# A decoder layer on one core: self-attention regrouped from head pairs by token tile to four-head units by feature chunk, rotation by DMA, expert products four rows wide

### What is the reference?

```python
# x (8, 512, 512), ctx (8, 120, 512), all float32; 16 heads of 32
def attn(x):                      # causal, rotary
    q, k, v = heads(x @ Wq.T), heads(x @ Wk.T), heads(x @ Wv.T)
    q, k = rope(q), rope(k)       # t*cos + rot*sin, rot = pairs (-t[2i+1], t[2i])
    s = einsum('bhqd,bhkd->bhqk', q, k) / 32 + where(i >= j, 0, -1e4)
    return merge(softmax(s) @ v) @ Wo.T + bo
def xattn(ctx, x):                # 120 context tokens, masked j <= i
    q, k, v = heads(x @ Wq.T + bq), heads(ctx @ Wk.T + bk), heads(ctx @ Wv.T + bv)
    return merge(softmax(where(j <= i, q @ k.T * 32**-0.5, -inf)) @ v) @ Wo.T + bo
def ffn(x):                       # product-key experts and a gated MLP
    q = x @ Wq.T                  # 2 halves x 4 expert heads x 64
    sx, ix = top_k(sim with keys, half 0, 8); sy, iy = top_k(..., half 1, 8)
    scores, pk = top_k(all 64 sums, 8); indices = (ix*128 + iy)[pk]    # of 8192
    w = silu(x . down_embed[indices]) * softmax(scores)   # 32 rows a token
    mlp = silu(x @ Wg.T) * (x @ Wu.T) @ Wd.T              # 2048 wide
    return mlp + sum(w * up_embed[indices])
x = layernorm(x + attn(x)); x = layernorm(x + xattn(ctx, x)); x = layernorm(x + ffn(x))
```

### Which lines change?

Self-attention is regrouped: a unit is one token tile of one feature chunk, which is four heads, each in its own 32 rows of the array; there are 16 units instead of 32, and all four PSUM banks of the scores belong to one unit. The query and key projections of the later chunks, and the first parts of the output projection, stand between units. The rotation matmul goes: VectorE multiplies the projection once by a signed sine and once by the cosine, and a pair of DMAs exchanges even and odd partitions. Cross-attention has four units of four heads with all token tiles. In ten of the 16 expert units the product for four gathered rows is one VectorE instruction and ScalarE forms the sums; nine instead of eight units run beside the MLP. The last expert row is gathered like any other, so its separate handling goes. The diff, cut to its core:

```diff
-PAIRS = H // 2
-SELF_UNITS = TT * PAIRS
-CROSS_UNITS = TT * 2
-UNITS = SELF_UNITS + CROSS_UNITS
+GROUP = 4
+TILE_ORDER = (3, 2, 1, 0)
+SELF_UNITS = CC * TT
+UNITS = SELF_UNITS + CC
+SPREADS = 2 * CC
 
...
+NOW_STEPS = NOW_UNITS * WIDE_STEPS
 NOW = NOW_UNITS * TOPK
-MLP_STEPS = [12] * 2 + [13] * 8 + [10, 6]
+ALL_STEPS = WIDE * WIDE_STEPS + (EUNITS - WIDE) * NARROW_STEPS
+MLP_STEPS = [4, 8] + [9] * 8 + [8, 7]
 assert len(MLP_STEPS) == CHUNKS - TT and sum(MLP_STEPS) == NOW_STEPS
 
-
-ROTATIONS = 2 * CC
-PLACES = ([9]
-          + [3] * 2 + [4] * 6 + [2]
-          + [0, 2, 2, 2, 2, 2, 2, 2]
-          + [1, 1, 1, 5, 0, 0, 1, 1]
...
-
-SELF_END = SELF_UNITS + 6
+START = (4, 3, 0, 7, 7, 5, 2)
+BESIDE_SELF = (2, 1, 2, 1, 2, 1, 2, 1, 2, 1, 2, 1, 3, 2, 2, 1)
+BESIDE_OUT = (2, 3, 2, 3)
+BESIDE_CROSS = (8, 0, 5, 5, 5, 5, 5, 5)
+BESIDE_LAST = (3, 3, 3, 8)
+PLACES = START + BESIDE_SELF + BESIDE_OUT + BESIDE_CROSS + BESIDE_LAST
+FIRST_SELF = len(START)
+FIRST_OUT = FIRST_SELF + SELF_UNITS
+FIRST_CROSS = FIRST_OUT + len(BESIDE_OUT)
...
+def heads_at_once(u):
+
+
+    return 1 if u >= SELF_UNITS or tile_of(u) >= 2 else 2
+
...
+            def swap(b, i):
+
+                sp.wait_ge(sined_ready, at(b, 2 * CC, i + 1))
+                for odd in range(2):
+                    sp.dma_start(swapped[1 - odd:P:2, i % 2, :], sined[odd:P:2, i % 2, :]).then_inc(swap_in[i % 2], 16)
 
...
-            def rotate_qk(b, i):
-                pe.wait_ge(qk0_ready, at(b, 8, i + 1))
...
-                mm(rot_banks[i % 2], lhsT=rotate[:, :], rhs=qk0[:, i % 2, :], start=True, stop=True).then_inc(rot_done, 1)
-
-            def project_v(b, t, h):
-
...
-            def self_scores(b, u):
-                t, p = divmod(u, PAIRS)
...
-                    pe.wait_ge(rope_ready, at(b, 8, 8))
-                    if earlier(b):
...
-                        pe.wait_ge(acc_taken, at(b, TT, 0))
-                if u >= 2:
-                    pe.wait_ge(p_ready, at(b, UNITS, u - 1))
-                for hh in range(2):
-                    r = 64 * (p % 2) + 32 * hh
-                    mm(S[u % 2][:, hh, 0:width], lhsT=qT[r:r + 32, p // 2, t * P:width],
-                       rhs=kT[r:r + 32, p // 2, 0:width], start=True, stop=False)
-                for hh in range(2):
-                    last = mm(S[u % 2][:, hh, t * P:width], lhsT=identh[:, :], rhs=maskh[:, :], start=False, stop=True)
-                last.then_inc(s_done, 1)
...
-                for k in range(t + 1):
-                    for hh in range(2):
-                        h = 2 * p + hh
-                        r = 64 * (p % 2) + 32 * hh
-                        last = mm(O[r:r + HD, (p // 2) * P:(p // 2 + 1) * P], lhsT=vtok[:, k, h * HD:(h + 1) * HD],
-                                  rhs=pT[:, u % 2, hh, k * P:(k + 1) * P], start=(k == 0), stop=(k == t))
-                last.then_inc(pv_done, 1)
...
+            def self_scores(b, u):
+                g, t = u // TT, tile_of(u)
...
+                        pe.wait_ge(const_ready, 1)
+                else:
+                    pe.wait_ge(p_ready, at(b, 2 * UNITS, 2 * u))
+                for hh in range(GROUP):
+                    r = HD * hh
+                    mm(S[:, hh, 0:width], lhsT=qT[r:r + HD, g, t * P:width], rhs=kT[r:r + HD, g, 0:width],
+                       start=True, stop=False)
+                for hh in range(GROUP):
+                    last = mm(S[:, hh, t * P:width], lhsT=identh[:, :], rhs=maskh[:, :], start=False, stop=True)
+                last.then_inc(s_done, 1)
...
+            def cross_scores(b, u):
+                g = u - SELF_UNITS
...
+                for hh in range(GROUP):
+                    mm(S[:, hh, 0:LKV], lhsT=identb[:, :], rhs=maskb[:, :], start=True, stop=False)
+                for t in range(TT):
+                    for hh in range(GROUP):
+                        r = HD * hh
+                        last = mm(S[:, hh, t * LKV:(t + 1) * LKV], lhsT=qT[r:r + HD, g, t * P:(t + 1) * P],
+                                  rhs=k2T[r:r + HD, g, :], start=(t > 0), stop=True)
...
+            def self_values(b, u):
+                g, t = u // TT, tile_of(u)
...
+                for k in range(t + 1):
+                    for hh in range(GROUP):
+                        h = GROUP * g + hh
+                        last = mm(O[HD * hh:HD * (hh + 1), t * P:(t + 1) * P], lhsT=vtok[:, k, h * HD:(h + 1) * HD],
+                                  rhs=pT[:, hh, k * P:(k + 1) * P], start=(k == 0), stop=(k == t))
+                last.then_inc(pv_done, 1)
...
+            def cross_values(b, u):
+                g = u - SELF_UNITS
...
+                    h = GROUP * g + hh
+                    last = mm(O[HD * hh:HD * (hh + 1), :], lhsT=v2[0:LKV, h * HD:(h + 1) * HD], rhs=pT[0:LKV, hh, :],
+                              start=True, stop=True)
+                last.then_inc(pv_done, 1)
...
-            def cross_values(b, v):
-                g = v % 2
...
-                for c in range(CC):
-                    for hh in range(2):
-                        if c == 0:
-                            pe.wait_ge(pt_ready, at(b, 2 * UNITS, 2 * u + hh + 1))
-                        r = 64 * g + 32 * hh
-                        h = 4 * c + 2 * g + hh
-                        last = mm(O[r:r + HD, c * P:(c + 1) * P], lhsT=v2[0:LKV, h * HD:(h + 1) * HD],
-                                  rhs=pT[0:LKV, v % 2, hh, c * P:(c + 1) * P], start=True, stop=True)
-                last.then_inc(pv_done, 1)
...
+            def beside_self(b, u):
+
+
+                g, i = divmod(u, TT)
+                if g < CC - 2 or (g == CC - 2 and i < 2):
+                    project_qk(b, 2 * g + 3 + i // 2, range(2) if i % 2 == 0 else range(2, CC))
+                if g == CC - 1 and i in (0, 2):
+                    project_out(b, 0, range(2) if i == 0 else range(2, 3))
+
...
-                for i in range(8):
-                    project_qk(b, i)
-                    if i == 1 and earlier(b):
-                        down(b - 1, CHUNKS - 1)
-                    if i >= 1:
-                        rotate_qk(b, i - 1)
...
-                    tile, stage = divmod(u - PAIRS, PAIRS)
-                    if u < SELF_UNITS:
-                        self_scores(b, u)
-                    if u in (1, 2):
-                        project_v(b, 2, u - 1)
-                    if u in (4, 5):
-                        project_v(b, 3, u - 4)
-                    if u == SELF_UNITS:
-                        self_values(b, u - 2)
...
-                project_fq(b, 2, 0)
-                project_fq(b, 3, 0)
-                turn_norm(b, TT + 3)
+                project_qk(b, 0)
+                project_qk(b, 1)
+                if earlier(b):
+                    down(b - 1, CHUNKS - 1)
+                for t in range(TT):
+                    project_v(b, t)
+                project_qk(b, 2)
+                for u in range(SELF_UNITS):
+                    if u >= 1:
+                        turn(b, u - 1, 0)
+                    self_scores(b, u)
+                    if u >= 1:
+                        turn(b, u - 1, 1)
+                    if u >= 1 and u % TT == 0:
+                        spread_sums(b, u // TT - 1)
+                        self_values(b, u - 1)
+                        beside_self(b, u)
+                    else:
+                        beside_self(b, u)
+                        if u >= 1:
+                            self_values(b, u - 1)
+                for half in range(2):
+                    turn(b, SELF_UNITS - 1, half)
+                project_k2(b)
+                spread_sums(b, CC - 1)
+                self_values(b, SELF_UNITS - 1)
+                project_out(b, 1, range(3))
+                project_out(b, 0, range(3, CC))
+                project_out(b, 1, range(3, CC))
+                project_out(b, 2)
+                project_out(b, 3)
+                turn_norm(b, 0)
+                turn_norm(b, 1)
+                pe.wait_ge(spread_ready, at(b, SPREADS, CC))
+                pe.wait_ge(xt_ready, at(b, 2 * TT, 2))
+                for j in range(2):
...
+            def expert_sums(b, q, half):
+
+
+                t, h = divmod(q, EH)
+                act.wait_ge(prod_ready, at(b, 2 * WIDE, 2 * q + half + 1))
+                for e in range(half * TOPK // 2, (half + 1) * TOPK // 2):
+                    row = rowsG[:, (q * TOPK + e) % SLOTS, 0:D]
+                    last = nc.scalar.activation(row, row, ACT.Identity,
+                                                accum_out=dots[:, t, h * TOPK + e:h * TOPK + e + 1])
+                last.then_inc(sums_ready, 1)
+
...
+                    n = turned_before(u) + half * (2 // at_once) + part
+                    act.wait_ge(t_done, at(b, TURNS, n + 1))
+                    if u >= 1 or earlier(b):
+                        act.wait_ge(pv_done, at(b, UNITS, u))
+                    hh = 2 * half + part
```

(188 more changed lines are left out.)

902 lines of the change are left out of this document (391 added, 511 removed), and 4 rows, old and new, of the table PLACES.

### What did one profiled run look like?

One profiled execution on the slowest core, in us unless ns is written; L12 is line 12 of the kernel. 1 busy time (PEld: TensorE's weight loads), 2 busy tenths in 40 slices (PEclk: granted clock), 3 DMA queues, 4 the chain that ended last, 5 costly groups with the idle time before them and its releaser, 6 DMA issues.

```text
span 3471.5 us, 51929 instructions
## 1 busy us (share of the span) xinstructions
PE 3243.3 (93%) x16032; PEld 1902.4 (55%) x16032; DVE 2778.2 (80%) x7335; ACT 1076.9 (31%) x3401; POOL 1334.2 (38%) x1189
## 2 busy tenths in 40 slices
PE   8999989999899999899998998989989999899986
PEld 4674456744566445654467544674456744567432
DVE  2449888798888988789787997879888798887974
ACT  2550045400553015520164102641035500454111
POOL 3004642146322563226521365214643056431464
PEclk9999999999999999999999999999999999999997
DMA  3016633266333663237522474225833167332654
GB/s 127 25 50 190 227 120 106 77 195 225 99 96 118 193 196 89 88 121 226 183 88 76 150 259 154 70 81 175 267 117 101 62 192 244 117 115 71 194 159 114
DMA packets 204328, 482.22 MB, mean 139 GB/s; under 512 B 87952, under 2 KB 89360, under 8 KB 201968
## 3 DMA queue, kind: packets, MB, share of 16 engines
q0 software_dynamic: 150016, 281.21, 26.8%
q1 hardware_dynamic: 54000, 197.29, 16.4%
HBM read 734.14 MB, written 8.39 MB: 214 GB/s over the span
## 4 chain that ended last, share of the span: by engine, by line
PE 54%; DVE 31%; issue 7%; ACT 5%; POOL 2%; DMA 1%; SPq 0%; DVEq 0%; POOLq 0%; ACTq 0%
PE S L613 9%; PE T L602 8%; PE M L373 7%; DVE y L1063 5%; PE M L602 5%; PE O L602 5%; DVE rowsG L1016 4%; PE O L457 4%; PE S L427 4%; PE T L442 4%; DVE top1i L971 3%; ACT vp L754 2%; DVE top L969 2%; PE T L556 1%; ACT vp L744 1%
## 5 line engine op out<-in xcount | busy, mean ns | idle before, releaser
L1206 POOL DMA_INDIRECT rowsG<-table_dram,idx x1024 | 1134.0, 1107 | 1406.7 <-DVE y L1063 958.3
L1016 DVE CUSTOM_DVE_ANT_0 rowsG<-rowsG,x 128x512 f32<-128x512 f32 x1024 | 737.7, 761 | 89.9 <-DMA rowsG<-table_dram,idx 54.3
L1063 DVE SCALAR_TENSOR_TENSOR y<-rowsG,gvalid,y 128x512 f32<-128x512 f32 x944 | 718.3, 761 | 24.1
L613 PE MATMUL S<-ring,qT 128*128 128x512 f32 x1024 | 461.8, 594 | 11.1 <-DVE qT L1102 10.9
L713 ACT ACTIVATE pT<-T 128x512 f32<-128x512 f32 (+4 forms) x704 | 306.8, 486 | 512.5 <-PE T L442 242.9
L602 PE MATMUL T<-actT,ring 128*128 128x512 f32 x1024 | 450.7, 593 | 0.0
L613 PEld LDWEIGHTS S<-ring,qT 128*128 128x128 f32 x1024 | 193.0, 190 | 261.8 <-issue 236.7
L602 PEld LDWEIGHTS T<-actT,ring 128*128 128x128 f32 x1024 | 193.9, 190 | 242.1 <-issue 241.1
L744 ACT ACTIVATE vp<-S,nmax 128x512 f32<-128x512 f32 (+3 forms) x512 | 266.4, 531 | 97.0 <-DVE nmax L896 95.6
L896 DVE TENSOR_REDUCE nmax<-S 128x2 f32<-128x256 f32 (+3 forms) x256 | 209.8, 821 | 105.4 <-PE S L430 100.5
L427 PE MATMUL S<-kT,qT 32*128 32x384 f32 (+3 forms) x1024 | 211.4, 490 | 48.7 <-DVE kT L891 48.7
(11 more groups left out here) (154 smaller groups left out, 4356.4 us busy)
## 6 DMA issues: line engine op xcount, KB each, us to landing
ring<-pieces_dram SPq DMA_DIRECT2D x336, 512.0 KB, 4.7
rowsG<-table_dram,idx POOLq DMA_INDIRECT x1024, 4.7
xT<-x_feat_dram SPq DMA_DIRECT2D x8, 1024.0 KB, 8.6
xres<-x_tok_dram SPq DMA_DIRECT2D x8, 1024.0 KB, 11.4
out_dram<-y POOLq DMA_DIRECT2D x32, 256.0 KB, 3.3
ctxT<-ctx_feat_dram SPq DMA_DIRECT2D x8, 240.0 KB, 12.0
bo_all<-rows_dram SPq DMA_DIRECT2D x2, 256.0 KB, 5.2
cos<-consts_dram SPq DMA_DIRECT2D x1, 256.0 KB, 5.3
```

Source lines behind the costliest of these rows:

```text
L613: last = mm(accs[t], lhsT=hid[k % 2][:, t * P:(t + 1) * P], rhs=w, start=(k == 0), stop=(k == CHUNKS - 1))
L1016: return v.tensor_tensor_reduce(out=rowsG[:, g % SLOTS, 0:D], in0=rowsG[:, g % SLOTS, 0:D], in1=x2[:, t, :], scale=1.0, scalar=0.0, op0=AL ...
L1063: ins = v.scalar_tensor_tensor(out=y3[:, t, :], in0=rowsG[:, g % SLOTS, D:EROW], scalar=gvalid[:, t, e:e + 1], in1=base, op0=ALU.mult, op1 ...
L1206: g.indirect_dma_start(out=rowsG[:, n % SLOTS, :], out_offset=None, in_=table, in_offset=bass.IndirectOffsetOnAxis(ap=idx[:, t, e:e + 1], ...
```

### What were the times without the change?

| what | value |
|---|---|
| median of 3 runs | 3471.04 us (3467.54 to 3489.72) |
| profiled execution: own time / span | 3473.22 us / 3471.5 us |
| TensorE matmul busy | 3243.3 us (93%), 16032 instructions |
| TensorE weight load busy (overlaps) | 1902.4 us (55%) |
| VectorE busy | 2778.2 us (80%) |
| ScalarE busy | 1076.9 us (31%) |
| GpSimd busy | 1334.2 us (38%) |
| chain that ended last | PE 54%, DVE 31%, issue 7%, ACT 5% |
| expert row additions (L1063), DVE | 944 of 761 ns |
| granted TensorE clock, mean | 0.976 of full speed |

### Faster or slower?

Slower: a run takes 13.8% more time than it did.

The changed kernel takes 3948.96 us, median of 4 runs (3942.94 to 3960.9), against 3469.29 us for the kernel before beside it: a ratio of 1.138, with a 95% interval of 1.135 to 1.141. It is 480 us slower. The profiled execution has a span of 3941.7 us, and its mean granted TensorE clock is 0.891 (0.976 before).

A forecast was written before the change was run, and what follows sets the result against it. The prediction took TensorE to bound the kernel: 3471 us, less 260 of TensorE work in rotation and attention, plus 50 of waits, gave 3261, said as 3260 us; range 3120 to 3420 us.

The forecast's parts named there:

- the sentence that the MLP is untouched: MLP stage on TensorE: its work stays as it was, so the gain must come from matmuls in the attention stages.
- its companion that the wide products only lower VectorE's load: Expert steps: 160 wide products replace 640 of 1024 dots; VectorE ends some 130 us lower and does not become the limit.
- The stated way to the other side: Attention loop sets unit length, expert steps delay maxima: 160 units lose 2 us each, ending about 3560 us; slower: 0.10.
- the single score buffer: Attention scores: two maxima and the second pair's exponentials precede the next scores, nearly 5 us a full-width unit with the scores.
- The attention's own sum: TensorE in attention: rotation 66, products with V 65, self scores 80, cross-attention's products about 50; sum given as 260 us less.
- 50 us of waits: Whole run: time added for waits on the one score buffer, which projections fill only in part.
- self scores: Self-attention's score matmuls on TensorE: with four row groups, 211 us was estimated to become 130, 80 less.
- products with V: 2560 attention matmuls on TensorE: overlap of four heads instead of two was to take 187.4 us to 120, 65 less.
- the premise that narrow scores hardly gain: Self-attention's narrow score matmuls: hardly any gain from four row groups, assumed within the estimate of 130 us.
- Cross-attention's products with V: Cross-attention on TensorE: 128 wide matmuls instead of 1024, about 50 us less.
- The prediction's 522 ns for a full-array matmul: Rotation matmuls, 33.4 us over 64: taken as full-array cost, against 282 ns for a full-width score in pairs.

### Why was the prediction wrong?

The prediction said 3260 us, 6% faster, with a probability of 0.84 for faster; the kernel takes 3949 us, 13.8% slower than before. The direction was wrong.

**The main cause.** The new order of the expert steps takes the look-ahead away from the gathers. In a wide unit the products over the next unit's eight rows come before the additions of this unit. So all 16 row slots hold two units, the next gathers can only be issued as the additions free slots, and the first thing VectorE needs afterwards is those rows. Eight issues at 1.3 us or more and a landing of 6.4 us take longer than the additions, some 6 us, and the rest is waited out in each unit: VectorE stood idle 744 us before the wide products, 656 of them beside the MLP. The activation for the MLP's second product is multiplied by the same VectorE in the same queue, so TensorE stood idle 452 us there (11 before), and since the granted clock fell in those pauses (0.76 over a window in which TensorE was busy for 9.9 of 20 us, 1.00 in the dense ones), the same 1024 matmuls took 141 us more. The two make 582 of the 612 us by which the MLP stretches grew; the other stretches became shorter and hid a part of it. With nothing changed but the place of the two products, one behind four and one behind all eight additions, the kernel took 3483 us: 466 of the 480 us of the loss were gone, with the same instructions and the same traffic.

**The failing step** was the sentence that the MLP is untouched, so that the gain must come from the attention, with its companion that the wide products only lower VectorE's load and do not make it the limit. The matmuls of the MLP are untouched; the expert steps that share VectorE with it are not. The count of VectorE's busy time was right in direction (130 us less were forecast, it fell from 2778 us to 2573), and it did not settle the matter: the engine became late by waiting, not by working. The slots and the order could have been read from the diff and the page before: 1.1 us for one issue, 4.7 us of landing, 16 slots, and eight rows of one unit plus eight of the next in use at the moment of the product.

**What was overlooked besides.** The change also fetches rows that the kernel before skipped. The product of two top-8 lists gives indices up to 16383 for a table of 8192 rows; by the bytes (264 of 537 MB) about half of the rows are clamped to the last one. 281 MB became 545 MB, and the landing 6.4 us instead of 4.7. Skipping them again in the changed kernel, with the last row's contribution left out of the output, gave 3783 us, 166 us less, and where the products are undone it is worth 50 us (3384 against 3334). The prediction counted only the removal of the last row's separate handling.

**The stated way to the other side was not the one that came.** It said that the single score buffer would make the loop of scores, maxima and exponentials set each unit's length, and cost 320 us. (Added to 3260 that makes 3580, not the 3560 that was written.) The seven stretches between the MLP stages, which hold the attention, became 164 us shorter (1878 to 1714 us), and the one before the first MLP 13 us. One expert unit of each batch had moved out of them to the MLP, which may be a part of this gain: with single dots (one VectorE instruction for each gathered row, as before the change) and eight units left there they took 1769 us.

**The attention's own sum held for TensorE, not for the time.** The prediction took 260 us from TensorE's work and added 50 us of waits. With single dots and the clamped rows skipped, which leaves of the change the attention and the rotation (and leaves the last expert row out), the kernel took 3334 us and TensorE's busy time was 2982 us against 3243: 261 less. That the sum fits is in part luck. Two terms were too small (self scores 211.4 to 117.3 us where 130 was estimated, products with V 187.4 to 96.4 where 120 was), and the premise that narrow scores hardly gain was wrong: those of 128 columns fell from 35.9 to 16.1 us. Cross-attention's products with V gave 38 us (75.0 to 36.9) instead of 50. Other groups grew, and the mean granted clock was 0.944 instead of 0.976, but that it accounts for all of that was not shown. The span less the busy time, however, rose from 228 to 348 us, 120 instead of 50. Of this, 34 us is the wait of self-attention's transposes for the exponentials (18.9 to 52.5) and 21 us the same in cross-attention (32.6 to 53.1). The first is almost wholly one wait of 5 to 8 us in each batch, at the first unit of self-attention, and not a loss in every unit; the second is three of some 2 us in each batch. Both are places where the single score buffer would show, though that was not tried by itself. 47 us is the wait for diagonal matrices after the last MLP (26.6 to 73.8), where VectorE makes them instead of ScalarE and the next unit's dots also stand ahead of the weighting of this one. So the attention part was worth 135 us, 4%, and not 210.

**Are wide products worth anything here?** With the products placed later, the kernel is at 1.003 of the one before, yet with single dots it takes 3384 us, 99 less. The MLP stretches show the loss, 1379 us against 1198. What stands there is a wait of VectorE of 216 us for ScalarE, which must sum four rows (617 ns each) and apply its activation before the weights exist, and one of TensorE of 98 us for VectorE; that the first brings about the second was not tried by itself. Whether three units of slots would keep both was not tried.

The Trainium skill, page "TensorE: Matmul & The Clock Gate", section "Why this matters for your kernels", reports a speedup of 3.07 for four matmuls with 32 rows and 512 columns in distinct row groups. The traces here agree: in a stream a full-array matmul of that width cost 451 ns (461.8 us over 1024), one of a pair in different row groups 282 ns (72.1 us over 256) and one of four 152 ns (38.9 us over 256), a factor of 3.0; with single dots and skipped rows the last was 167 ns (42.8 us over 256), a factor of 2.7. The prediction's 522 ns for a full-array matmul came from the rotation, whose matmuls stood two at a time between others, so that the end of each pair, which overlaps the next matmul, was counted in full.

### What carries over to other kernels?

With a ring of buffers, count what is occupied at the moment of use: if an operation on the next unit is moved ahead of the release of this one and the ring holds just two units, the time of issue and transfer is exposed in each turn. Putting the operation behind the release mended it here; a larger ring was not tried. An engine that has the lower busy time can still become the limit, if the work of another stage stands behind a wait in its queue; ask for each moved step what it will wait for and who stands behind it. And a bounds check that skips rows is part of the cost of a gather: compare the bytes, not the number of packets.

### What did the runs show of the hardware?

- Small matmuls overlapped about twice as well in fours as in pairs: products with V of 128 columns, with 32 columns of the array each, cost 73 ns each in pairs and 38 ns in fours (187.4 and 97.0 us over 2560), and the 128-column scores went from 140 ns (35.9 us over 256) to 63 ns (16.1 over 256). Wider scores gained less: those of 512 columns went from 282 to 152 ns, those of 384 from 229 (58.5 us over 256) to 139 (35.6 over 256).
- An indirect DMA with skipped rows counts as many packets as one without (150016 in both), but carried 281 instead of 545 MB and landed in a median of 4.7 instead of 6.4 us; with the order of work kept and the skipping alone put back it was 4.5 instead of 6.4, and with single dots 4.7 instead of 7.4. The HBM bytes read in the pages before and after the change are nearly the same (734.14 and 733.61 MB), which stays unexplained.
- Even with the MLP's own matmuls unchanged, TensorE's mean granted clock beside the MLP fell from 1.00 to between 0.74 and 0.91 in the windows in which it was busy for 8 to 15 of 20 us. At the lower of its two levels, 1.2 GHz, the matmuls of 512 columns started 853 ns apart in a stream, at 2.4 GHz 429 ns.
